# Another order of work between the last mixing steps and the expert tiles of a two-layer network

## The diff under test

Steps 17 and 18 get a loop of their own on TensorE, the scalar and the vector engine. In it the ranks leave the values product, the gate and the scan come first, and the placements come behind the scan. The last group's third norm and the placement of group 13 go behind tile 0's copy. The plan of the 55 later tiles is spread and listed one slot or two later. The padding stores go between the loads of tiles 8 to 15, each with its register read. The last two groups' scatters go in halves in slots 3 to 6, with the results of tiles 1 to 4 behind them, and eight result buffers replace five. The last two parts of the results are loaded by two queues. One semaphore counts both additions of a part.

```diff
-    TURN, OUTS = ring.TURN, 5
+    TURN, OUTS = ring.TURN, 8
...
@ sync: loads
             for j in range(EARLY):
                 load(j)
-            sp.wait_ge(planned, ROWS_B)
-            firsts = [sp.value_load(headi[0:1, e:e + 1], ...) for e in range(ER)]
-            sp.wait_ge(pad_set, 2)
-            for row in firsts:
-                sp.dma_start(sorted_rows[bass.ds(row, E_SLOTS), :]..., empty[:, :, :]).then_inc(pads_in, 16)
+                e = j - (EARLY - ER)
+                if e >= 0:
+                    sp.wait_ge(planned, ROWS_B)
+                    sp.wait_ge(pad_set, 2)
+                    row = sp.value_load(headi[0:1, e:e + 1], ...)
+                    sp.dma_start(sorted_rows[bass.ds(row, E_SLOTS), :]..., empty[:, :, :]).then_inc(pads_in, 16)
...
             for c in (7, 8):
-                load_results(c)
+                load_results(c, (0,))        # choice 1 is loaded from the scalar engine's queue
...
@ gpsimd
+            half = SHARE // 2
             for s in range(SLOTS):
-                for m in range((s - 3) * 2, (s - 2) * 2):
-                    if 0 <= m < 2 * SHARE:
-                        scatter(GROUPS - 2 + m // SHARE, range(m % SHARE, m % SHARE + 1))
-                if tile(s - SECOND):
-                    results_back(s - SECOND)
+                if 3 <= s < 7:
+                    m = s - 3
+                    scatter(GROUPS - 2 + m // 2, range(m % 2 * half, (m % 2 + 1) * half))
+                for j in {3: (), 4: (1, 2), 5: (), 6: (3, 4)}.get(s, (s - SECOND,)):
+                    if tile(j):
+                        results_back(j)
...
@ scalar: the last two steps
+            for k in range(GROUPS + 1, STEPS):
+                turned(k - 3, yt_full, PT1, YT, yt_out, vg_full, 2)
+                turned(k - 5, zt_full, PO, ZT, zt_out, lg_full, 1)
+                shares(k - 6)
+                copy(k - 5)
+                gate(k - 3)
+                act.wait_ge(scales, k + 1)
+                if valid(k - 2):
+                    act.wait_ge(yt_full, k - 2)
+                    apply(1, k, YN, yn)
+                act.wait_ge(scattered[(k - 4) % ZBUFS], scattered_by(k - 4 - ZBUFS))
+                apply(2, k, ZX[:, (k - 4) % ZBUFS, 0, :, 0:C], zn)
...
@ vector: the last two steps
+            for k in range(GROUPS + 1, STEPS):
+                rwkv_residual(k - 4)
+                scan(k - 3)
+                places(k - 6)
+                if valid(k - 2):
+                    ffn_residual(k - 2)
+                    norm_stats(1, k - 2)
+                norm_stats(2, k - 4)
+                if k == PLAN_A + 8:
+                    list_tiles(0, EARLY, PT0, SEGS_A, 1)
+                rsqrts(k)
+                best_two(k - 5)
+                if k == PLAN_A + 7:
+                    find_tiles(0, EARLY, PT0, SEGS_A, VA)
             g = GROUPS - 1
-            places(g - 2)
             rwkv_residual(g)
-            norm_stats(2, g)
-            rsqrts(g + 4)
...
             for s in range(SLOTS):
                 if tile(s):
                     expert_turned(s)
+                if s == 0:
+                    places(g - 2)
+                    norm_stats(2, g)
+                    rsqrts(g + 4)
...
-                if s == 6:
+                if s == 7:
                     find_tiles(1, NT - EARLY, PO, SEGS, VB)
-                if s == 7:
+                if s == 9:
                     list_tiles(1, NT - EARLY, PO, SEGS, 3)
...
@ tensor: the last two steps
+            for k in range(GROUPS + 1, STEPS):
+                pe.wait_ge(yn, TPG * (k - 2))
+                pe.wait_ge(yt_out, k - 3)
+                turn(YN, yt_full, k - 3, PT1)
+                route_turn(k - 5)
+                if k == PLAN_A + 8:
+                    turn_lists(0, EARLY, PT0)
+                    ranks(k - 6)
+                values_gates(k - 3, False)      # False: without the ranks
+                router(k - 5)
+                if k == PLAN_A + 7:
+                    pe.wait_ge(ht_out, GROUPS)
+                    spread_plan(0, EARLY, PT0, VA, VA.shape[1])
...
+                if s == 0:
+                    ranks(g - 2)
...
-                if s == 6:
+                if s == 7:
                     spread_plan(1, NT - EARLY, PO, VB, VB.shape[1])
...
-                if s == 7:
-                    turn_lists(1, NT - EARLY, PO)      # ahead of the second product of tile s-2
+                if s == 8:
+                    turn_lists(1, NT - EARLY, PO)      # behind the second product of tile s-2
```

More of the change, by code:

```diff
@@ L995, in mixers_and_experts @@
         y_in = [sem(f"y_in{i}") for i in range(len(Y))]
-        (t2_full, t2_out, h_full, h_out, y_full, y_biased, y_out, tgt, mixed, added, x_out) = (
-            sem(n) for n in "t2_full t2_out h_full h_out y_full y_biased y_out tgt mixed added x_out".split())
+        (t2_full, t2_out, h_full, h_out, y_full, y_biased, y_out, tgt, added, x_out) = (
+            sem(n) for n in "t2_full t2_out h_full h_out y_full y_biased y_out tgt added x_out".split())
         N_IN = 16 * len(tables.loads)
@@ L1078, in all_returned, with load_results @@
                     sp.wait_ge(returned[i], SUB * 16 * ((tiles - 1 - i) // OUTS + 1))
-            def load_results(c):
+            def load_results(c, choices=range(TOP)):
                 first, n, needs = PARTS_BACK[c]
@@ L1083, in load_results @@
                 if c >= len(Y):
-                    sp.wait_ge(added, c - len(Y) + 1)
-                for k in range(TOP):
+                    sp.wait_ge(added, TOP * (c - len(Y) + 1))
+                for k in choices:
                     sp.dma_start(Y[c % len(Y)][:, k, 0:n * C], results.rearrange("(k p t) c -> p k (t c)", k=TOP, p=P)[
@@ L1090, in store @@
                 first, n, _ = PARTS_BACK[c]
-                sp.wait_ge(added, c + 1)
+                sp.wait_ge(added, TOP * (c + 1))
                 sp.dma_start(out.rearrange("b (t p) c -> p (b t) c", p=P)[:, first:first + n, :],
@@ L1104, in _ @@
                 load(j)
-            sp.wait_ge(planned, ROWS_B)
-            firsts = [sp.value_load(headi[0:1, e:e + 1], min_val=0, max_val=ER * CAP - E_SLOTS) for e in range(ER)]
-            sp.wait_ge(pad_set, 2)
-            for row in firsts:
-                sp.dma_start(sorted_rows[bass.ds(row, E_SLOTS), :].rearrange("(n p) c -> p n c", p=P), empty[:, :, :])\
-                    .then_inc(pads_in, 16)
+                e = j - (EARLY - ER)
+                if e >= 0:
+                    sp.wait_ge(planned, ROWS_B)
+                    sp.wait_ge(pad_set, 2)
+                    row = sp.value_load(headi[0:1, e:e + 1], min_val=0, max_val=ER * CAP - E_SLOTS)
+                    sp.dma_start(sorted_rows[bass.ds(row, E_SLOTS), :].rearrange("(n p) c -> p n c", p=P), empty[:, :, :])\
+                        .then_inc(pads_in, 16)
             sp.wait_ge(listed, 4)
@@ L1268, in _ @@
             act.wait_ge(consts, 18)
-            for k in range(STEPS):
+            for k in range(GROUPS + 1):
                 if valid(k - 1):
@@ L1328, in _ @@
                     shares(g)
+            for i in range(OUTS):
+                act.wait_ge(returned[i], SUB * 16 * ((NT - 1 - i) // OUTS + 1))
+            for c in (7, 8):
+                first, n, _ = PARTS_BACK[c]
+                act.wait_ge(added, TOP * (c - len(Y) + 1))
+                nc.scalar.dma_start(Y[c % len(Y)][:, 1, 0:n * C], results.rearrange("(k p t) c -> p k (t c)", k=TOP, p=P)[
+                    :, 1, first * C:(first + n) * C]).then_inc(y_in[c % len(Y)], 16)
         @block.vector
@@ L1644, in _ @@
                     norm_stats(2, k - 4)
-                if k == PLAN_A + 8:
-                    list_tiles(0, EARLY, PT0, SEGS_A, 1)
                 if norms(k) and k > 0:
@@ L1694, in add_results @@
                 dve.wait_ge(y_in[c % len(Y)], 32 * (c // len(Y) + 1))
-                nc.vector.tensor_tensor(xn, xn, Y[c % len(Y)][:, 0, 0:n * C], ALU.add).then_inc(mixed, 1)
-                dve.wait_ge(mixed, c + 1)
+                nc.vector.tensor_tensor(xn, xn, Y[c % len(Y)][:, 0, 0:n * C], ALU.add).then_inc(added, 1)
+                dve.wait_ge(added, TOP * c + 1)
                 nc.vector.tensor_tensor(xn, xn, Y[c % len(Y)][:, 1, 0:n * C], ALU.add).then_inc(added, 1)
@@ L1791, in second_product, with values_gates @@
                 mm.then_inc(o_full, 1)
-            def values_gates(g):
+            def values_gates(g, with_ranks=True):
                 if g == 0:
@@ L1811, in values_gates @@
                         mm.then_inc(vg_full, 1)
-                    if n == 1 and valid(g - 2):
+                    if n == 1 and valid(g - 2) and with_ranks:
                         ranks(g - 2)
@@ L1894, in _ @@
                     router(k - 5)
-                if k == PLAN_A + 7:
-                    pe.wait_ge(ht_out, GROUPS)
-                    spread_plan(0, EARLY, PT0, VA, VA.shape[1])
                 if valid(k - 1):
@@ L1901, in _ @@
```

(2 more changed lines are left out.)

## What the kernel has to compute

```python
# time mixing: a decayed running sum over the sequence, two products, a gate
_, prev = lax.scan(lambda s, xt: (xt + s * d, s), init, x)
v = (x * mix_v + prev * (1 - mix_v)) @ Wv.T
r = sigmoid((x * mix_r + prev * (1 - mix_r)) @ Wr.T)
x = x + r * (v @ Wo.T)            # of the normalized x
...
# mixture of experts: every token goes to the best 2 of 8 experts, 128 -> 512 -> 128
logits = _ln(xf) @ router_w.T + router_b
topw, topi = top_k(softmax(logits), 2)      # weights made to sum to 1
ys = expert(...)                  # gelu(_ln(xf) @ W1.T + B1) @ W2.T + B2, for each expert
x = x + einsum('te,etd->td', gates, ys)
```

## Baseline

| | us |
|---|---|
| median of 3 runs | 1058.73 (1057.13 to 1060.04) |
| the profiled execution's own time | 1058.46 |
| its span | 1056.7 |
| TensorE matmul busy (PE) | 932.9 (88% of the span) |
| vector engine busy (DVE) | 725.7 (69%) |
| scalar engine busy (ACT) | 656.1 (62%) |
| GpSimd busy (POOL) | 513.6 (49%) |

### Its profile

The page is one execution under the profiler, slowest core; times in us unless marked ns, Lnnn a source line. Parts: engine busy times, 40 slices in busy tenths (PEclk is TensorE's granted clock), DMA queues, the critical chain, the costliest instruction groups (busy, mean ns, idle before and its releaser), DMA issues.

```text
span 1056.7 us, 24777 instructions
## 1 busy us (share of the span) xinstructions
PE 932.9 (88%) x7911; PEld 660.0 (62%) x7911; DVE 725.7 (69%) x2128; ACT 656.1 (62%) x1433; POOL 513.6 (49%) x808
## 2 busy tenths in 40 slices
PE   2699999999999999978998889985887899999992
PEld 0244444444444445457787777764776899999992
DVE  6789998888898889443678888888642233343544
ACT  2178888888888888844588777863433344444440
POOL 5566665556666661000005555555576355555552
PEclk9889999999999999987899998996899899999996
DMA  7322223222222322033012222213245444466865
GB/s 206 89 63 64 67 64 104 67 69 69 64 64 65 104 70 59 3 103 128 32 51 78 77 69 77 80 39 109 97 142 146 146 154 158 161 217 203 276 208 180
DMA packets 91243, 111.50 MB, mean 106 GB/s; under 512 B 13524, under 2 KB 68426, under 8 KB 91120
## 3 DMA queue, kind: packets, MB, share of 16 engines
q1 hardware_dynamic: 82048, 92.61, 29.1%
q0 software_dynamic: 8640, 16.93, 4.9%
q10 hardware_dynamic: 432, 0.39, 0.2%
HBM read 29.65 MB, written 23.09 MB: 50 GB/s over the span
## 4 chain that ended last, share of the span: by engine, by line
PE 29%; DVE 17%; issue 3%; DMA 3%; SPq 3%; ACT 1%; POOL 0%; DVEq 0%; POOLq 0%; ACTq 0%
PE mix_bpt L1931 11%; PE mix_bph L1921 6%; PE mix_bpvg L1921 5%; DVE mix_stat L1376 3%; DVE mix_ST L1431 2%; PE mix_bpt L1913 1%; PE mix_bpvg L1807 1%; PE mix_bpo L1788 1%; DVE X L1448 1%; PE mix_bph L1775 1%; DMA L<-attn_WX 1%; PE mix_bpvg L1808 1%; DVE mix_MM L1444 1%; SPq L1042 1%; DVE X L1437 1%
## 5 line engine op out<-in xcount | busy, mean ns | idle before, releaser
L599 DVE TENSOR_REDUCE attn_NM<-attn_smax 128x2 f32<-128x512 f32 x512 | 325.6, 683 | 45.8 <-PE attn_smax L729 43.6
L524 ACT ACTIVATE attn_PR<-attn_score 128x512 f32<-128x512 f32 x512 | 278.3, 599 | 58.9 <-PE attn_score L745 56.1
L1171 POOL DMA_INDIRECT sorted_rows<-mix_ZX,mix_SI x128 | 126.4, 988 | 178.8 <-issue 126.6
L1179 POOL DMA_INDIRECT results<-mix_YS,mix_IT x142 | 141.1, 994 | 129.8 <-DVE mix_IT L1678 85.4
L729 PE MATMUL attn_smax<-attn_KP,attn_QP 64*128 64x256 bf16 x1024 | 170.9, 279 | 16.6 <-DMA attn_KP<-attn_edge 14.0
L745 PE MATMUL attn_score<-attn_QP,attn_KP 64*128 64x256 bf16 x1024 | 165.4, 273 | 11.6 <-DVE attn_NM L599 8.8
L1309 ACT ACTIVATE mix_W<-mix_bph,L 128x256 f32<-128x256 f32 x142 | 60.4, 473 | 162.0 <-PE mix_bph L1921 162.0
L745 PEld LDWEIGHTS attn_score<-attn_QP,attn_KP 64*128 64x128 bf16 x1024 | 70.8, 94 | 115.0 <-ACT attn_PR L524 81.3
L1931 PEld LDWEIGHTS mix_bpt<-attn_W2T,mix_W 128*128 128x128 f32 x1136 | 137.7, 192 | 5.2 <-issue 1.7
L1931 PE MATMUL mix_bpt<-attn_W2T,mix_W 128*128 x1136 | 138.6, 275 | 1.3 <-DVE mix_YB L1685 0.7
L1685 DVE TENSOR_TENSOR mix_YB<-mix_bpt,L 128x256 f32<-128x256 f32 x71 | 30.1, 424 | 159.3 <-PE mix_bpt L1931 156.7
(11 more groups left out here) (316 smaller groups left out, 1590.7 us busy)
## 6 DMA issues: line engine op xcount, KB each, us to landing
L<-attn_WX SPq DMA_DIRECT2D x71, 322.0 KB, 2.8
attn_QP<-attn_S SPq DMA_DIRECT2D x96, 128.0 KB
attn_KP<-attn_S SPq DMA_DIRECT2D x93, 128.0 KB
W2raw<-sorted_rows SPq DMA_DIRECT2D x71, 130.0 KB, 2.1
mix_W<-L SPq DMA_DIRECT2D x32, 257.0 KB
attn_w_raw<-results SPq DMA_DIRECT2D x14, 512.0 KB, 4.9
attn_w_raw<-in_L_ffn_w SPq DMA_DIRECT2D x16, 256.0 KB, 6.1
out<-X SPq DMA_DIRECT2D x7, 512.0 KB, 4.3
```

Source lines behind the costliest of these rows:

```text
L524: nc.scalar.activation(PR[:, n % PRB, :], SC[n % SCB][:, :], ACT.Exp).then_inc(exp_out, 1)
L599: nc.vector.tensor_reduce(NM[:, k % NMB, :, h ^ 1], PM[n % SCB][:, :].rearrange("p (t m) -> p t m", t=TPB), AX.X, ALU.max, negate=True).th ...
L1171: nc.gpsimd.indirect_dma_start(out=sorted_rows, out_offset=bass.IndirectOffsetOnAxis(ap=SI[:, g % ZBUFS, n, i:i + 1], axis=0), in_=ZX[:, g ...
L1179: nc.gpsimd.indirect_dma_start(out=results, out_offset=bass.IndirectOffsetOnAxis(ap=IT[:, j % OUTS, n:n + 1], axis=0), in_=YS[:, j % OUTS, ...
```

## Measured

Change in run time: -1.6%.

The changed kernel takes 1041.92 us (median of 4 runs, 1039.36 to 1042.99) against 1059.38 us for the kernel before (the three runs above and a fourth): 17.5 us less, a ratio of 0.9837 with a 95% interval of 0.9816 to 0.9858. The profiled execution took 1039.36 us, with a span of 1037.6 us against 1056.7.

What follows compares the result with a forecast made beforehand. From about 707 us the vector engine was taken to set the pace, later TensorE. Gains of 3.5 + 6 + 12 + 0.7 = 22 us gave 1037 us, range 1028 to 1047.

Steps and rivals of the forecast that it cites:

- The end of the mixing steps: Last mixing steps, reordered: tile 0 starts about 5 us earlier, tile 1 and later routing are delayed; 3.5 us net.
- The second plan: TensorE's 3.90 us wait for the plan's last row, cold matmuls and list wait shrink; some 6 us after about 1 returned.
- The padding and the second load phase: Between loads, seven of eight paddings are out of the way; nearly all 10.6 us idle in 801 to 823 goes; 12 us.
- tile 16 lands before TensorE asks: Second load phase: with padding between loads and scatters finished earlier, tile 16 arrives before TensorE needs it; within the 12 us.
- The end: Last four loads, issued in 1.83 us on one queue: two queues save about 0.7 us.
- The scatters: Second load phase: scatters finished earlier help tile 16 land before TensorE asks; no size of its own, within the 12 us.

## Afterwards

### Why the prediction was right, and where it was too high

The kernel became 17.5 us faster (ratio 0.9837), where 22 us and 1037 us had been forecast, within 1028 to 1047. The main cause is TensorE's wait ahead of the second load phase. Before, the loading queue read eight registers and stored eight paddings between the load of tile 15 and that of tile 16, and TensorE idled 10.63 us; with this work spread between the loads it idles 2.08 + 1.78 us. With the padding alone put back, the kernel took 1047.2 us, 7.6 more. The mixing steps and the plan bring the rest: their old order, put back alone, costs 5.3 and 4.1 us. The three make 17.0 of the 17.5 us, each known to some 3 us.

**The end of the mixing steps, forecast 3.5 us, measured 4.8.** The forecast let tile 0 start 5 us earlier and gave 1.5 us back to tile 1 and the routing of the last groups. Tile 0's turn came 3.9 us earlier (734.09 instead of 738.03), as the last group's statistics had stood behind that turn, ahead of tile 0's copy. But nothing was given back: the second products of tiles 0 and 3 came 4.9 and 4.8 us earlier, and the plan's last row, from 770.40 to 765.55, 4.8 us. TensorE's three long waits for the vector engine there (6.69, 4.12 and 5.61 us) became 4.73, 2.45 and 1.99, while short waits of 0.7 to 1.3 us for the scalar and the vector engine grew from three to six. With the old order of these steps the kernel took 5.3 us more, and the later tiles went at the same pace.

**The second plan, forecast 6 us, measured 5.8 in its own stretch.** The wait of 3.90 us ahead of the spread went, with slow matmuls and a short wait for the lists; 0.83 us came back at the next tile, since the vector engine still computes the plan, as forecast. With the plan's old slots put back alone the kernel took 4.1 us more, with an interval of some 3 us to either side; in the traces it was 2.7 us between tiles 3 and 14, as TensorE then waited less for tiles 15 and 16.

**The padding and the second load phase, forecast 12 us, measured 7.9. This is the step that failed:** "tile 16 lands before TensorE asks". It landed late, and 3.85 us of idle time stayed. The forecast took the stores for free between loads. In fact a padding with its register read made the queue's period 4.29 us a tile on average, against 3.73 us of TensorE and 2.7 to 2.8 us of the queue without padding. So the loads' head start on TensorE's request shrank from 6.2 us at tile 9 to 3.3 us at tile 15, about what a load needs (0.5 us to the issue of its weights and a median 2.9 us to their landing). Then two landings were late: tile 15's weights came 4.87 us after their issue instead of 2.9, and the last store took 4.24 us, ahead of the load of tile 16. Both ran beside a 16 KB packet of the instruction queue, and all but a sixteenth of each was through nearly 2 us before the rest. By these times some 2 us of idle time would have stayed without that delay (an estimate); that the packet caused it was not tested by itself.

With the padding issued by the scalar engine's queue, both waits went: from tile 7 to tile 14 it took 26.12 us instead of 30.64, so the full 12 us were there to be had (38.53 before). The head start at tile 15 was then still 6.2 us, and the kernel took 1037.0 us against 1057.7 us of the kernel before in the same rounds. The Trainium skill says in "Trainium Kernel Development and Optimization", section Key Constraints, that the queues of several engines feed the same 16 DMA engines and that issuing from several saves only the issue time. This case agrees: with the same stores on the other queue the DMA engines worked at a share of 0.68 against 0.56, and what was gained was time on the loading queue.

The forecast of the whole came nearer than this step, as the 4.1 us missing here were made up in part by the 1.3 us that the mixing steps brought beyond their forecast.

**The end, forecast 0.7 us, measured nothing.** Two queues issued the last loads in 1.35 and 0.84 us instead of 1.83, but the load's piece of the chain took 5.00 us instead of 4.79, and from the last results' first scatter to the end it took 17.36 us against 17.26. The 0.6 us gained behind tile 14 lie ahead of that.

**The scatters.** The forecast named them as a help for tile 16. With the old order of scatters the kernel took the same time (1041.9 us): the last padding store was later than the last scatter in either order.

### What to carry to other kernels

Work that a queue does between two loads is free only while the queue's whole time per tile, reads of registers included, stays below the compute engine's; add it up (here 4.29 against 3.73 us) before taking the idle time as gained. A head start that is used up also leaves nothing to take in a late landing: 3.3 us were too few for one of 4.87 us after issue, while with the padding on another queue a head start of 7.3 us (tile 9) took in one of 4.8 us. When one gap closes, follow the chain anew: here it left TensorE for 39 us, and the 5.8 us that the plan's change brought in its stretch were 2.7 us when it alone was undone, part of which the late landings may explain. A condition that several producers must meet is moved only by the last of them, here the padding and not the scatters.

### What the runs showed of the hardware

By the rows a register read and a padding store of 130 KB cost the issuing queue some 0.45 and 0.42 us, yet with them its period grew from 2.7 to 2.8 us a tile (the loads of tiles 16 to 18) to 4.29 us. Late landings went together with 16 KB packets of the instruction queue: in the changed kernel's trace from 750 us on, a load of weights with such a packet beside it took a median 2.49 us from its first packet to its last (13 loads), the others 1.16 us (53 loads). A wait of 2.08 us left the next four matmuls at 1.03 us and the granted clock of the stretch at 1.00 (2.4 GHz); after the 10.63 us wait of the kernel before the same four took 1.92 us, with a clock of 0.82 over the stretch, part of it at the lower level of 1.2 GHz. So the shorter waits also spared cold matmuls.
